# Scores of the later groups from fp16 halves of scaled x, transposed on chip, with the softmax one step earlier

**Trace summary.** How to read it: one execution, slowest core, us unless ns; L and a number is a source line. 1 busy time by engine, 2 the same in 40 slices (tenths; PEclk the granted TensorE clock), 3 DMA queues, 4 the chain that set the end, 5 groups by cost and what they waited for, 6 DMA issues and landing times.

```text
span 243.2 us, 3947 instructions
## 1 busy us (share of the span) xinstructions
PE 235.8 (97%) x1260; PEld 136.6 (56%) x1260; DVE 169.6 (70%) x341; ACT 145.9 (60%) x252; POOL 54.4 (22%) x154
## 2 busy tenths in 40 slices
PE   6999999999999999999999999999999999999993
PEld 2899437457544584458544854476447744444472
DVE  1676899976897876777768775877587753873443
ACT  2222787981669347943795379546873589266442
POOL 1002175410601233023302330132104310132000
PEclk9999999999999999999999999999999999999999
DMA  6999988695258724972397258734774324413622
GB/s 192 367 428 388 377 290 158 133 352 86 46 146 210 299 82 92 255 281 93 85 252 264 108 108 237 229 160 89 232 239 175 72 57 89 172 43 86 214 92 86
DMA packets 49533, 44.80 MB, mean 184 GB/s; under 512 B 42630, under 2 KB 42886, under 8 KB 46445
## 3 DMA queue, kind: packets, MB, share of 16 engines
q1 hardware_dynamic: 48565, 43.37, 57.7%
q0 software_dynamic: 288, 1.05, 2.4%
q10 hardware_dynamic: 664, 0.18, 0.3%
HBM read 25.66 MB, written 8.39 MB: 140 GB/s over the span
## 4 chain that ended last, share of the span: by engine, by line
PE 86%; DMA 7%; SPq 3%; ACT 2%; DVE 1%; issue 0%; DVEq 0%; ACTq 0%
PE re L503 9%; PE im L503 9%; PE im L504 9%; PE re L504 9%; PE re L505 9%; PE im L505 9%; PE score_bank L551 7%; DMA angle_n<-in_theta_noise 7%; PE att L481 3%; PE att L479 2%; PE re L564 2%; PE im L564 2%; PE re L566 2%; PE im L566 2%; PE re L568 2%; PE im L568 2%
## 5 line engine op out<-in xcount | busy, mean ns | idle before, releaser
L773 ACT ACTIVATE h<-x,shift,rstd 128x512 f32<-128x512 f32 x28 | 22.7, 811 | 34.6 <-POOL shift L382 34.6
L551 PEld LDWEIGHTS score_bank<-a_keys,xTb 128*128 128x128 f32 x192 | 35.9, 190 | 8.2
L503 PE MATMUL re<-w_hi,hT 128*128 128x512 f16 x100 | 37.9, 379 | 0.0
L503 PE MATMUL im<-w_hi,hT 128*128 128x512 f16 x100 | 37.9, 379 | 0.0
L505 PE MATMUL re<-w_hi,hT 128*128 128x512 f16 x100 | 37.9, 379 | 0.0
L505 PE MATMUL im<-w_hi,hT 128*128 128x512 f16 x100 | 37.9, 379 | 0.0
L504 PE MATMUL re<-w_lo,hT 128*128 128x512 f16 x100 | 37.9, 379 | 0.0
L504 PE MATMUL im<-w_lo,hT 128*128 128x512 f16 x100 | 37.9, 379 | 0.0
L1055 DVE SCALAR_TENSOR_TENSOR h_split<-h,h_split 128x512 f16<-128x512 f32 x32 | 22.1, 692 | 20.9 <-ACT h_split L777 20.2
L551 PE MATMUL score_bank<-a_keys,xTb 128*128 128x77 f32 x192 | 32.8, 252 | 0.0
L792 ACT ACTIVATE sq_re<-re 128x512 f32<-128x512 f32 x27 | 15.8, 586 | 17.2 <-PE re L505 12.1
(11 more groups left out here) (181 smaller groups left out, 425.7 us busy)
## 6 DMA issues: line engine op xcount, KB each, us to landing
xTb<-in_xT SPq DMA_DIRECT2D x8, 1024.0 KB, 5.2
xb<-in_x SPq DMA_DIRECT2D x7, 1024.0 KB, 5.5
out_rows<-wv SPq DMA_DIRECT2D x7, 1024.0 KB, 3.9
wk<-in_Wk SPq DMA_DIRECT2D x2, 512.0 KB, 5.5
wqT<-in_WqT SPq DMA_DIRECT2D x4, 256.0 KB, 7.8
wv<-in_Wv SPq DMA_DIRECT2D x1, 1024.0 KB, 13.6
wo<-in_Wo SPq DMA_DIRECT2D x1, 1024.0 KB, 16.1
xb<-in_x SPq DMA_DIRECT2D x4, 256.0 KB, 16.2
```

The source lines that it names most:

```text
L503: nc.tensor.matmul(bank_[:, :], hT[j][:, 0, k, :], w_hi[part][:, k, :], start=(k == 0), stop=False)
L551: last = nc.tensor.matmul(score_bank[:, KEYS * j:KEYS * j + KEYS], xTb[:, k, P * j:P * j + P], a_keys[:, k, KEYS * batch:KEYS * batch + KEYS],
L773: nc.scalar.activation(h[j % 2][:, :], x2[b][:, j, :], ACT.Identity, bias=shift2[:, j:j + 1], scale=rstd2[:, j:j + 1]).then_inc(h_made, 1)
```

**Timings so far.**

| | before |
|---|---|
| measured times, us | 245.03, 245.35, 246.45 (median 245.35) |
| span of the profiled execution, us | 243.2 |
| TensorE busy | 235.8 us, 97% |
| VectorE busy | 169.6 us, 70% |
| ScalarE busy | 145.9 us, 60% |
| GpSimd busy | 54.4 us, 22% |
| TensorE clock granted | full in all 40 slices |
| main DMA queue, share of 16 engines | 57.7% |

**Task.**

```python
q = layernorm(x) @ Wq + bq                 # x: (2, 2048, 512)
k, v = ctx @ Wk + bk, ctx @ Wv + bv        # ctx: (2, 77, 512)
s = where(mask, q @ k.T / sqrt(512), -1e9) # 77 keys
x = x + softmax(s) @ v @ Wo + bo
h = layernorm(x)
re = h @ cos(theta + theta_noise)          # 512 x 512
im = h @ sin(phi + phi_noise)
out = x + sqrt(re * re + im * im)
```

**Change tried.** For groups 3 to 7 the load of transposed x goes away. Instead x is scaled row by row with `bound` (one over the root of its mean square), split into an fp16 high half (ScalarE) and low half (VectorE), and transposed by DMA, four transposes a group. `a_keys` is scaled and split once. A score tile then takes 12 fp16 products instead of 4 fp32 ones; the scale is undone in `factor` (GpSimd), which takes the place of `rstd1` in the logits. The halves of tiles 0 and 1 of group n+3 are made in step n, those of tiles 2 and 3 of group n+2 at the start of step n. The products are spread over three large ones instead of two. The softmax of group n+2 is taken in step n, not in step n+1. A third place each for x and x2 lies in buffers that the preparation no longer needs, so x of group n+4 is loaded in step n. The loops of the steps on ScalarE and SyncE, and in part on TensorE and GpSimd, are written out.

```diff
+        x_more = angle_w[1][:, :].rearrange("p (j d) -> p j d", j=TILES)
+        x2_more = angle_n[1][:, :].rearrange("p (j d) -> p j d", j=TILES)
+        x_of = [xb[0], xb[1], xb[0], x_more, xb[1], xb[0], x_more, xb[1]]
+        x2_of = [(x2[0], x2[1], x2_more)[m % 3] for m in range(GROUPS)]
+        xn_split = angle_n[0][:, :].bitcast(F16).rearrange("p (j s d) -> p j s d", j=TILES, s=2)
+        xnT = angle_w[0][:, :].bitcast(F16).rearrange("p (j s c r) -> p j s c r", j=TILES, s=2, c=CH)
...
+            def step(n):   # SyncE
+                if n < LAST:
+                    if n > 1:
+                        sp.wait_ge(att_mm, TILES * (n + 1))
+                    transpose_probs(n + 1)
+                if n == 1:
+                    sp.wait_ge(scores_mm, 3)
+                    transpose_x(3, [0])
                 transpose_h(n, [2])
+                if n == 1:
+                    transpose_x(3, [1, 2, 3])
+                elif n + 2 < GROUPS:
+                    transpose_x(n + 2, [2, 3])
                 transpose_h(n, [3])
-                if load:
-                    sp.wait_ge(scores_mm, n + 2)
-                    load_xT(batch, blk)
                 sp.wait_ge(result_made, n)
...
+                if n < LAST:
+                    transpose_h(n + 1, [0])
+                if n + 3 < GROUPS:
+                    sp.wait_ge(scores_mm, n + 3)
+                    transpose_x(n + 3, [0])
+                if n < LAST:
+                    transpose_h(n + 1, [1])
+                if n + 3 < GROUPS:
+                    transpose_x(n + 3, [1])
+                if n + 4 < GROUPS:
+                    sp.wait_ge(x2_made, TILES * (n + 2))
+                    load_x(n + 4)
...
+            def score_product(m, batch, i):   # TensorE
+                tile, r = divmod(i, 3 * CH)
+                k, term = divmod(r, 3)
+                if i == 0:
+                    pe.wait_ge(scores_read, m)
+                if r == 0:
+                    pe.wait_ge(xnT_ready[tile], 16 * (m - 2))
+                last = nc.tensor.matmul(score_bank[:, KEYS * tile:KEYS * tile + KEYS], xnT[:, tile, term // 2, k, :],
+                                        a_split[term % 2][:, k, KEYS * batch:KEYS * batch + KEYS],
+                                        start=(r == 0), stop=(r == 3 * CH - 1))
...
                     nc.tensor.matmul(bank_[:, :], hT[j][:, 0, k, :], w_hi[part][:, k, :], start=(k == 0), stop=False)
-                    score(m, batch, first + 2 * k)
+                    score_product(m, batch, first + 4 * k)
                     nc.tensor.matmul(bank_[:, :], hT[j][:, 0, k, :], w_lo[part][:, k, :], start=False, stop=False)
-                    score(m, batch, first + 2 * k + 1)
+                    score_product(m, batch, first + 4 * k + 1)
                     last = nc.tensor.matmul(bank_[:, :], hT[j][:, 1, k, :], w_hi[part][:, k, :],
                                             start=False, stop=(k == CH - 1))
+                    score_product(m, batch, first + 4 * k + 2)
+                    score_product(m, batch, first + 4 * k + 3)
...
-                feed(n, 1, 1)
+                if more:
+                    feed_and_score(n, 1, 1, n + 2, 1 - batch, 0)
...
+            def high_x(m, j):   # ScalarE
+                act.wait_ge(bound_made, m - 2)
+                act.wait_ge(xnT_ready[j], 16 * (m - 3))
+                nc.scalar.activation(xn_split[:, j, 0, :], x_of[m][:, j, :], ACT.Copy,
+                                     scale=bound[:, j:j + 1]).then_inc(xn_hi_made, 1)
...
+            def low_x(m, j):   # VectorE
+                dve.wait_ge(xn_hi_made, TILES * (m - 3) + j + 1)
+                nc.vector.scalar_tensor_tensor(out=xn_split[:, j, 1, :], in0=x_of[m][:, j, :], scalar=bound[:, j:j + 1],
+                                               in1=xn_split[:, j, 0, :], op0=ALU.mult,
+                                               op1=ALU.subtract).then_inc(xn_lo_made, 1)
...
+            def step(n):   # VectorE
+                m, q, r = n + 1, n + 2, n + 3
+                add_squares(n - 1, 3)
+                if q < GROUPS:
+                    low_x(q, 2)
+                    low_x(q, 3)
+                if r < GROUPS:
+                    stats_of_x(r)
+                finish(n - 1)
+                add_squares(n, 0)
+                if r < GROUPS:
+                    dve.wait_ge(stats1_made, r + 1)
+                    mean_of_x(r)
                 low_half(n, 3)
...
+                if q < GROUPS:
+                    logits_of(q, q % 2)
+                    top_of(q)
+                if r < GROUPS:
+                    low_x(r, 1)
+                residual(m, 2)
```

More of the change, by code:

```diff
@@ L63 @@
 TINY = 1e-30
+A_SCALE = 32768.0
 STACK = 3 * KEYS
@@ L108, in build @@
         keep_off = sb("keep_off", [P, KK])
+        a_split = [sb(f"a_split{i}", [P, CH, KK], F16) for i in range(2)]
+        a_energy = sb("a_energy", [P, 1])
+        a_norm = sb("a_norm", [P, TILES])
+        a_norm_inv = sb("a_norm_inv", [P, TILES])
+        a_scale = sb("a_scale", [P, 1])
+        a_root = sb("a_root", [P, TILES])
+        a_unscale = sb("a_unscale", [P, TILES])
         c_mid = sb("c_mid", [P, KK])
@@ L200, in build @@
         w_hi_ready, w_ready = sem("w_hi_ready"), sem("w_ready")
-        x_loaded = [sem("x_loaded0"), sem("x_loaded1")]
+        x_loaded = [sem(f"x_loaded{m}") for m in range(GROUPS)]
         ld_second_x = [sem(f"ld_second_x{j}") for j in range(TILES)]
@@ L206, in build @@
         stats1_made, mean1_made, eps1_added, rstd1_made = (sem(f"{n}") for n in ("stats1_made", "mean1_made", "eps1_added", "rstd1_made"))
+        mean_squared_made, energy_made, bound_made = sem("mean_squared_made"), sem("energy_made"), sem("bound_made")
+        energy_root_made, root_unscaled_made, factor_made = (sem(f"{n}") for n in ("energy_root_made", "root_unscaled_made", "factor_made"))
+        xn_hi_made, xn_lo_made = sem("xn_hi_made"), sem("xn_lo_made")
+        xnT_ready = [sem(f"xnT_ready{j}") for j in range(TILES)]
         scores_mm, scores_read, top_found = (sem(f"{n}") for n in ("scores_mm", "scores_read", "top_found"))
@@ L284, in transpose_probs, with transpose_x @@
                 sp.dma_start_transpose(pT[:, :, :], p_split[:, :, :].rearrange("p t s -> p (t s)")).then_inc(pT_ready, 16)
[L286 to L291 removed]
+            def transpose_x(m, tiles):
+                for j in tiles:
+                    sp.wait_ge(xn_lo_made, TILES * (m - 3) + j + 1)
+                    sp.dma_start_transpose(xnT[:, j, :, :, :].rearrange("p s c r -> p (s c) r"),
+                                           xn_split[:, j, :, :].rearrange("p s d -> p (s d)")).then_inc(xnT_ready[j], 16)
+            def step(n):
[6 more added lines that the diff above has]
+                    transpose_x(3, [0])
                 transpose_h(n, [2])
[L293 to L294 removed]
+                if n == 1:
+                    transpose_x(3, [1, 2, 3])
+                elif n + 2 < GROUPS:
+                    transpose_x(n + 2, [2, 3])
                 transpose_h(n, [3])
[L296 to L298 removed]
                 sp.wait_ge(result_made, n)
[L300 to L302 removed]
+                sp.dma_start(out[(n - 1) % 2, (n - 1) // 2], result[:, :, :]).then_inc(stored, 16)
+                if n < LAST:
[10 more added lines that the diff above has]
+                    load_x(n + 4)
             transpose_h(0, [0])
@@ L319, in _ @@
             transpose_probs(1)
+            sp.wait_ge(sine_made, 4)
+            load_x(3)
             transpose_h(0, [3])
@@ L322, in _ @@
             transpose_h(1, [1])
[L323 to L328, removed]
+            sp.wait_ge(x2_made, TILES * 2)
+            load_x(4)
+            for n in range(1, GROUPS):
+                step(n)
             for j in range(TILES - 1):
@@ L363, in rstd_of_x, with bound_of_x, factor_of_x @@
                 nc.gpsimd.tensor_tensor(rstd1[:, :], veps1[:, :], minus_half[:, :], ALU.pow).then_inc(rstd1_made, 1)
+            def bound_of_x(m):
+                pool.wait_ge(mean1_made, m + 1)
+                pool.wait_ge(xn_lo_made, TILES * (m - 3))
+                nc.gpsimd.tensor_tensor(veps1[:, :], mv1[:, :, 1], eps[:, :], ALU.add).then_inc(eps1_added, 1)
+                nc.gpsimd.tensor_tensor(mean_squared[:, :], mv1[:, :, 0], mv1[:, :, 0], ALU.mult).then_inc(mean_squared_made, 1)
+                pool.wait_ge(eps1_added, m + 1)
+                pool.wait_ge(mean_squared_made, m - 2)
+                nc.gpsimd.tensor_tensor(energy[:, :], veps1[:, :], mean_squared[:, :], ALU.add).then_inc(energy_made, 1)
+                pool.wait_ge(energy_made, m - 2)
+                nc.gpsimd.tensor_tensor(bound[:, :], energy[:, :], minus_half[:, :], ALU.pow).then_inc(bound_made, 1)
+            def factor_of_x(m):
+                pool.wait_ge(eps1_added, m + 1)
+                nc.gpsimd.tensor_tensor(rstd1[:, :], veps1[:, :], minus_half[:, :], ALU.pow).then_inc(rstd1_made, 1)
+                pool.wait_ge(scores_read, m)
```

(216 more changed lines are left out.)

124 lines of the change are left out of this document (70 added, 54 removed).

**Estimate beforehand.** TensorE was taken to bound the kernel, busy throughout each 25.35 us step. From 245.35 us, 5.5 us saved on score products and 1.5 us of new TensorE waits gave 241.3 us, range 237.5 to 247.0.

**Effect.** New time over old: 1.0091, so slower.

The changed kernel took 248.18 us (median; 246.76 to 249.20), the kernel before, timed again beside it, 245.30 us: ratio 1.0091, 95% interval 1.0053 to 1.0128, so it is 0.5 to 1.3% slower (the quotient of the two medians is 1.012). The profiled execution took 246.76 us, the fastest of four, with a span of 245.0 us; the spans of the other three were 0.9 to 2.4 us longer.

A forecast was written before the change was run, and what follows sets the result against it.

The forecast's parts named there:

- The score products: TensorE, groups 3 to 7: 16 fp32 products (2.9 us) become 48 fp16 ones (1.8 us), saving 5.5 us in five groups.
- The added roundings and subtractions: Four each per group on ScalarE and VectorE, 2.5 and 2.8 us a step, all off TensorE's path.
- The waits given back: New TensorE waits from strict order on engines and one DMA queue: 1.5 us allowed, mostly in step 1.
- a DMA share of an estimated 0.8: Four more transposes a step replace a 1 MB load, raising the DMA share from 0.60, off TensorE's path.
- The strongest way to the other side: VectorE waits for x, delaying tile 3's transpose; TensorE waits over 1 us each step; near 248 us; slower: chance 0.24.
- The wait of the first step: Step 1: group 3's load, statistics, rounding and transpose squeezed ahead of its scores; most of the 1.5 us allowed.

**Why the prediction was wrong.**

**The score products: right.** The forecast took 0.18 us for an fp32 score product and 0.037 us for an fp16 one, 5.5 us saved in five groups. The changed kernel's trace shows 0.036 us. Where nothing waits, a group takes 24.17 us instead of 25.32 us: 1.15 us a group, 5.75 us in five. The added roundings and subtractions of ScalarE and VectorE fitted too: a group with 21 us of VectorE work and 19 us of ScalarE work still took 24.17 us.

**The waits given back: wrong, and this is the step that failed.** The forecast allowed 1.5 us of new TensorE waits, mostly in the first step. The changed kernel has 7.6 us of them that the kernel before doesn't have: 1.5 us in the first step, but 5.75 us in the later ones and some 0.3 us at two other places. 7.6 us of waits less 5.75 us saved are 1.85 us, and the span of the profiled execution grew by 1.8 us. (That execution is the fastest of four; the medians are 2.9 us apart, and where the others lost the rest isn't known.) The forecast named the strict order on each engine and on the one DMA queue, but priced it for the first step alone. For the later steps it had an average, a DMA share of an estimated 0.8 (0.78 and 0.76 in two groups), and didn't ask what stands in front of what.

**The main cause** is the place of the 1 MB x load on the one DMA queue, among the added transposes. It was issued 1.1 us before the step's start; now the residual sum that it needs is ready later, two more transposes stand ahead of it, and it is issued 3.7 us into the step, directly ahead of the transposes of the probabilities and of h tile 2, which TensorE needs some 11 us into the step. The transpose of the probabilities lands 6.2 us after its issue instead of 3.1. TensorE's waits for these two are 3.7 of the 5.75 us; the other 2.05 us are for h tiles 3 and 0, whose transposes were issued as soon as VectorE had made the low halves. With the same load cut into three pieces and issued as its places came free, everything else as in the changed kernel, the kernel took 242.65 us instead of 248.18, 1.1% faster than before the change (ratio 0.9886, 0.9845 to 0.9926), and TensorE didn't wait at all after 100 us. That removed neither bytes nor transposes, and the DMA share of a group was higher, 0.85: the sum of DMA work isn't the cause. It ended both kinds of wait at once, the one behind the load on the queue and VectorE's for x.

The load and the transposes share it. With nearly all of the load left out the kernel took 242.43 us, with the x transposes left out 243.07 us; each alone takes away nearly all of the later waits (0.7 and 0.9 us are left of 5.75). Moving the transpose of the probabilities ahead of the load made it worse, 253.62 us: the h transposes were then the late ones, and VectorE waited longer for x, 12.2 instead of 6.6 us. By the Trainium skill, "DMA: Bandwidth & Descriptors", section "Queues, rings and completion order", each DMA engine takes one issuer's descriptors in ring order. The traces agree: the transpose of the probabilities landed after 6.2 us when issued behind the load and after 3.2 us when issued ahead of it.

**The strongest way to the other side: the right total, the mechanism in part.** It had the end near 248 us through VectorE waiting in order for the x load, so that the low half and the transpose of h tile 3 come late and TensorE waits over 1 us in each step, and through small products of 0.056 us. VectorE did wait for x, 6.6 us between 90 and 200 us, and TensorE did wait for h tile 3, but only 0.26 and 0.40 us in two steps; with the waits for tile 0, 2.05 us at most came by way of VectorE. The larger part, the transposes held up behind the load on the queue, it didn't have, and the small products weren't dearer. So its total came out partly by luck. With the statistics of x moved behind 3.7 us of other VectorE work the wait for x was gone, but one for ScalarE's root had taken its place, and the time was 248.67 us: what the wait for x costs alone stays open.

**The wait of the first step: foreseen in size, and in part in cause.** It was put down to the chain of group 3 (load, statistics, rounding, transpose) squeezed ahead of its scores. The trace has TensorE waiting not for a transpose but for ScalarE: a wait of 1.18 us for the scale that ends the statistics of group 3, four roundings, a table load and the root stand ahead of the first square, whose bank TensorE needs. The wait is still 1.1 us with the x transposes left out, so the transposes don't set it; that ScalarE's order does was read from the trace, not tried.

**What to carry to other kernels.**

When work moves off a full engine onto a shared DMA queue, write down the order of issue around each step boundary, with the landing time of every entry, and ask what stands ahead of the first transfer that the full engine needs; the share said nothing here: 0.78 came with waits, and 0.85 ran without one. A large load whose places come free tile by tile can be issued tile by tile: here that was worth 5.5 us. If reordering the urgent transfers only moves the wait to the next one, try to move or cut the large one.

**What the runs showed of the hardware that was not expected.**

- An fp16 product of 77 columns with a new 128x128 weight load each time costs 0.036 us between large products, close to the 0.032 us that its columns take at the rate of the 512-column product (0.216 us), though its weight load lasts 98 ns: the load is hidden almost entirely. Twelve of them cost 0.43 us, less than four fp32 products at 0.72 us.
- An issue of a DMA transpose occupied SyncE for 1.23 us as a rule. The second transpose behind the 1 MB load occupied it for 3.4 to 4.2 us; with a load of 256 KB there it was 1.39 us. So the issuing engine was held up while the load was under way, and with it everything after it in its program.
- In the kernel whose load was spread, the 1.0 us wait at the start of step 2 is for the h transpose of tile 0, which stands behind the first 512 KB piece. That this piece causes it was not tried. A wait of TensorE of about 1 us near 62 us of the profile is in five of seven profiles of the changed kernel and its variants, 0.2 us or none in the other two; its share in the spread between executions is open.
